# Two transformer blocks on eight cores: stack copies, value products and weight parts in another order and on other engines

## What was changed

1. Layer 2: the two copies of k's rounded rows into `k_stack` are issued by ScalarE, behind `k_high(1, 1)`, and no longer by SyncE. Layer 1 leaves them with SyncE.
2. Both layers: TensorE runs `rel_products(l, 0)`, `rel_products(l, 1)`, `v_products(l, 0)`, `v_products(l, 1)`.
3. Layer 1: w1's low part is VectorE's, one instruction ahead of `normalise(0, 0)` and one ahead of `normalise(0, 1)`.
4. Layer 1, first weights: ScalarE rounds the k weights ahead of the first `xn_hi` and the v weights ahead of its `k_stack` rows; GpSimd makes all three low parts, then `rel_weights`, then its `k_stack` rows; the copy `q_cols` goes from GpSimd to ScalarE.
5. The spread of the norm vectors is two matmuls into two banks, VectorE waits for each apart, and one filler fewer follows.

```diff
-FILL_FIRST, FILL_START, FILL_PADS, FILL_STACK, FILL_QUERY, FILL_NORM, FILL_SPLIT = 5, 3, 1, 6, 1, 8, 1
+FILL_FIRST, FILL_START, FILL_PADS, FILL_STACK, FILL_QUERY, FILL_NORM, FILL_SPLIT = 5, 2, 1, 6, 1, 8, 1
-        norm1_spread = C[:, 0:2 * D].rearrange("p (v d) -> p v d", d=D)
+        norm1_spread = [bank[:, 0:D] for bank in (C, DD)]
...
-                sp.wait_ge(s_khi, GROUPS * (l + 1))
                 if l == 0:
+                    sp.wait_ge(s_khi, GROUPS)
                     sp.wait_ge(s_krows, 2)
-                stack(k_stack, 0, HD, k_hi[:, :, :], s_dk)
-                stack(k_stack, 2, HD, k_hi[:, :, :], s_dk)
+                    for part in (0, 2):
+                        stack(sp, k_stack, part, HD, k_hi[:, :, :], s_dk)
...
                     pool.wait_ge(n_rstd[0], 1)
-                    qkv_weights_low(0)
-                    qkv_weights_low(1)
+                    for i in range(3):
+                        qkv_weights_low(i)
+                    rel_weights(0)
                     second_k_rows()
-                    rel_weights(0)
-                    qkv_weights_low(2)
-                    q_by_columns(0)
                     make_constants()
-                else:
-                    q_by_columns(l)
+                if l > 0:
+                    q_by_columns()
...
                     w1_high(0)
-                    first_w1_low()
...
+            def q_by_columns():
+                act.wait_ge(s_qf, GROUPS)
+                act.activation(q_cols[:, :, :].rearrange("p g (c r) -> p g c r", r=SIDE),
+                               q_full[:, :, :].rearrange("p g (r c) -> p g c r", c=SIDE), ACT.Copy).then_inc(s_qcols, 1)
...
             qkv_high(0)
+            qkv_high(1)
             for l in range(LAYERS):
                 high(0, l)
                 if l == 0:
-                    qkv_high(1)
+                    qkv_high(2)
                     first_k_rows()
-                    qkv_high(2)
...
                 k_high(l, 1)
+                if l == 0:
+                    q_by_columns()
+                else:
+                    act.wait_ge(s_khi, GROUPS * (l + 1))
+                    for part in (0, 2):
+                        stack(act, k_stack, part, HD, k_hi[:, :, :], s_dk)
                 rel_high(l, 0)
...
+            def w1_low(l, c):
+                dve.wait_ge(s_w1hi, l + 1)
+                dve.tensor_tensor(w1_lo[l][:, c, :], w1_in[l][:, c, :], w1_hi[l][:, c, :].bitcast(F32),
+                                  ALU.subtract).then_inc(s_w1lo, 1)
...
+                if first:
+                    dve.wait_ge(s_spread, 2)
                 dve.wait_ge(n_rstd[i], l + 1)
...
                 for g in range(QUADS):
+                    if l == 0 and g < 2:
+                        w1_low(0, g)
                     normalise(l, g)
...
-                pe.matmul(norm1_spread, ones[:, :], row_vectors[0][:, R_N1W:R_PROJ, :], start=True, stop=True).then_inc(s_spread, 1)
+                for at in (R_N1W, R_N1B):
+                    pe.matmul(norm1_spread[at], ones[:, :], row_vectors[0][:, at, :], start=True, stop=True).then_inc(s_spread, 1)
...
                 rel_products(l, 0)
+                rel_products(l, 1)
                 v_products(l, 0)
-                rel_products(l, 1)
                 v_products(l, 1)
```

More of the change, by code:

```diff
@@ L221, in rel_bank, with stack @@
             return rel_banks[w][0:GR, :].rearrange("p (g r c) -> p g r c" if w == 0 else "p (g c r) -> p g r c", g=GROUPS, c=SIDE)
+        def stack(engine, dst, part, count, src, done):
+            engine.dma_start(dst[rows_of(part, count), :, :].bitcast(F32), src.bitcast(F32)).then_inc(done, 16)
         block = ctx.enter_context(nc.Block())
@@ L251, in _ @@
             load_wp(0)
-            def stack(dst, part, count, src, done):
-                sp.dma_start(dst[rows_of(part, count), :, :].bitcast(F32), src.bitcast(F32)).then_inc(done, 16)
             for l in range(LAYERS):
@@ L260, in _ @@
                 sp.wait_ge(s_qhi, GROUPS * (l + 1))
-                stack(q_stack, 0, HD, q_hi[:, :, :], s_dq)
-                stack(q_stack, 1, HD, q_hi[:, :, :], s_dq)
-                sp.wait_ge(s_khi, GROUPS * (l + 1))
+                stack(sp, q_stack, 0, HD, q_hi[:, :, :], s_dq)
+                stack(sp, q_stack, 1, HD, q_hi[:, :, :], s_dq)
                 if l == 0:
+                    sp.wait_ge(s_khi, GROUPS)
                     sp.wait_ge(s_krows, 2)
-                stack(k_stack, 0, HD, k_hi[:, :, :], s_dk)
-                stack(k_stack, 2, HD, k_hi[:, :, :], s_dk)
+                    for part in (0, 2):
+                        stack(sp, k_stack, part, HD, k_hi[:, :, :], s_dk)
                 sp.wait_ge(s_qlo, l + 1)
-                stack(q_stack, 2, HD, q_lo[:, :, :], s_dql)
+                stack(sp, q_stack, 2, HD, q_lo[:, :, :], s_dql)
                 sp.wait_ge(s_klo, GROUPS * (l + 1))
-                stack(k_stack, 1, HD, k_lo[:, :, :], s_dkl)
+                stack(sp, k_stack, 1, HD, k_lo[:, :, :], s_dkl)
                 for w in range(2):
                     sp.wait_ge(s_rhi, 2 * l + w + 1)
-                    stack(q_stack, 3 + w, WS, rel_hi[:, w, :, :], s_drh[w])
+                    stack(sp, q_stack, 3 + w, WS, rel_hi[:, w, :, :], s_drh[w])
                     sp.wait_ge(s_rlo, 2 * l + w + 1)
-                    stack(q_stack, 5 + w, WS, rel_lo[:, w, :, :], s_drl[w])
+                    stack(sp, q_stack, 5 + w, WS, rel_lo[:, w, :, :], s_drl[w])
                 if l == 0:
@@ L342, in w1_high @@
                 pool.tensor_copy(w1_hi[l][:, :, :], w1_in[l][:, :, :]).then_inc(s_w1hi, 1)
-            def first_w1_low():
-                pool.wait_ge(s_w1hi, 1)
-                for c in range(2):
-                    pool.tensor_tensor(w1_lo[0][:, c, :], w1_in[0][:, c, :], w1_hi[0][:, c, :].bitcast(F32),
-                                       ALU.subtract).then_inc(s_w1lo, 1)
             edge, last = slice(0, 2 * WS), slice(2 * WS, PADT)
@@ L356, in by_edge @@
                 return t[:, :, edge].rearrange("p x (c r) -> p x r c", c=EDGE)
-            def q_by_columns(l):
-                pool.wait_ge(s_qf, GROUPS * (l + 1))
-                pool.wait_ge(s_rel, 2 * l)
+            def q_by_columns():
+                pool.wait_ge(s_qf, 2 * GROUPS)
+                pool.wait_ge(s_rel, 2)
                 pool.tensor_copy(q_cols[:, :, :].rearrange("p g (c r) -> p g c r", r=SIDE),
@@ L596, in _ @@
         def _(dve):
-            def next_w1_low():
-                dve.wait_ge(s_w1hi, 2)
-                for c in range(2):
-                    dve.tensor_tensor(w1_lo[1][:, c, :], w1_in[1][:, c, :], w1_hi[1][:, c, :].bitcast(F32),
-                                      ALU.subtract).then_inc(s_w1lo, 1)
+            def w1_low(l, c):
+                dve.wait_ge(s_w1hi, l + 1)
+                dve.tensor_tensor(w1_lo[l][:, c, :], w1_in[l][:, c, :], w1_hi[l][:, c, :].bitcast(F32),
+                                  ALU.subtract).then_inc(s_w1lo, 1)
             def next_qkv_weights_low():
@@ L612, in norm @@
                 first = i == 0 and l == 0
-                weight, bias = [norm1_spread[:, at, :] if first else vectors[l][:, 2 * (l + i - 1) + at, :] for at in range(2)]
+                weight, bias = [norm1_spread[at] if first else vectors[l][:, 2 * (l + i - 1) + at, :] for at in range(2)]
                 for a in range(TILES):
@@ L792, in _ @@
                     next_qkv_weights_low()
-                    next_w1_low()
+                    w1_low(1, 0)
+                    w1_low(1, 1)
             dve.wait_ge(s_f2, TILES * LAYERS - 1)
```

1 line of the change is left out of this document (added).

## The program it belongs to

```
xn   = layernorm(x) * w + b
win  = windows of 14 x 14 of xn, padded with zeros to 28 x 28     (four windows per image)
q,k,v = win @ qkv_w + qkv_b            (12 heads of 16 channels)
attn = (q * 16**-0.5) @ k.T + q @ Rh (by row distance) + q @ Rw (by column distance)
out  = softmax(attn) @ v @ proj_w + proj_b
x    = x + out                         (only the 16 x 16 real tokens are kept)
h    = gelu((layernorm(x) * w + b) @ fc1_w + fc1_b),   192 -> 768
x    = x + h @ fc2_w + fc2_b
```

## The kernel as it stood

| | us |
|---|---|
| median of 3 runs | 110.79 |
| the runs | 109.42 to 111.8 |
| the profiled execution's own time | 109.39 |
| span of its slowest core (core 1) | 107.6 |
| spans of its other cores | 105.8 to 107.4 |

### One profiled run, no edit

How to read it: one execution, slowest core, us unless ns; L and a number is a source line. 1 busy time by engine, 2 the same in 40 slices (tenths; PEclk the granted TensorE clock), 3 DMA queues, 4 the chain that set the end, 5 groups by cost and what they waited for, 6 DMA issues and landing times.

```text
span 107.6 us, 1909 instructions; the slowest of 8 cores (105.8 to 107.6 us)
## 1 busy us (share of the span) xinstructions
PE 96.0 (89%) x704; PEld 73.9 (69%) x704; DVE 62.1 (58%) x157; ACT 41.1 (38%) x92; POOL 35.4 (33%) x66
## 2 busy tenths in 40 slices
PE   6599699989992999989999699997999999989990
PEld 2135599757781685938995399964878766849990
DVE  2355652579997426587936645256998457663000
ACT  0709622321374256202671452312137657022411
POOL 7354994254298000029902043226320000020000
PEclk9999999999999669999999999999999999999999
DMA  2952388439999980000000006961000000000002
GB/s 46 229 171 47 101 273 239 136 87 302 201 164 197 348 308 24 0 3 0 6 0 0 0 0 209 261 182 49 0 0 0 0 6 0 0 3 0 0 0 73
DMA packets 6785, 9.86 MB, mean 92 GB/s; under 512 B 934, under 2 KB 4439, under 8 KB 6776
## 3 DMA queue, kind: packets, MB, share of 16 engines
q1 hardware_dynamic: 6342, 9.51, 32.1%
q10 hardware_dynamic: 434, 0.24, 1.4%
HBM read 5.76 MB, written 0.20 MB: 55 GB/s over the span
## 4 chain that ended last, share of the span: by engine, by line
issue 32%; PE 31%; DVE 13%; POOL 12%; DMA 6%; ACT 2%; SPq 1%; POOLq 1%; DVEq 0%
PE bank_cd L870 8%; DVE row_max L702 8%; PE bank_cd L1016 4%; POOL w_lo L347 3%; DMA q_stack<-rel_lo 3%; PE bank_g L801 3%; DMA row_vectors<-in_vectors 3%; PE bank_ab L801 3%; PE bank_h L807 3%; POOL w_hi L342 3%; PE bank_e L801 2%; POOL rel_heads L317 2%; PE bank_ab L815 2%; PE bank_h L801 2%; PE bank_cd L1024 2%
## 5 line engine op out<-in xcount | busy, mean ns | idle before, releaser
L807 PE MATMUL bank_h<-blank 128*128 128x512 bf16 x50 | 14.9, 423 | 1.0 <-DVE blank L754 1.0
L303 POOL TENSOR_TENSOR norm_rstd<-norm_var,minus_half 128x2 f32<-128x2 f32 x4 | 2.8, 699 | 32.2 <-DVE norm_var L622 32.2
L807 PEld LDWEIGHTS bank_h<-blank 128*128 128x128 bf16 x50 | 5.1, 105 | 6.7 <-issue 2.3
L481 ACT ACTIVATE xn_hi<-bank_ab 128x256 fp32r<-128x256 f32 x8 | 2.9, 383 | 15.8 <-PE bank_ab L815 15.7
L1016 PE MATMUL bank_cd<-w,hid 128*128 128x192 f32 x48 | 8.8, 326 | 0.0
L539 ACT ACTIVATE probs<-bank_e 128x480 f32<-128x480 f32 x10 | 5.7, 570 | 7.7 <-PE bank_e L945 7.7
L702 DVE TENSOR_REDUCE row_max<-bank_ab 128x4 f32<-128x1024 f32 x6 | 7.3, 1221 | 0.8 <-PE bank_ab L912 0.8
L1016 PEld LDWEIGHTS bank_cd<-w,hid 128*128 128x128 f32 x48 | 7.7, 190 | 0.0
L702 DVE TENSOR_REDUCE row_max<-bank_cd 128x4 f32<-128x1024 f32 x6 | 7.3, 1213 | 0.0
L667 DVE TENSOR_TENSOR rel_lo<-bank_cd,rel_hi 84x512 fp32r<-84x512 f32 x4 | 2.7, 687 | 6.6 <-ACT rel_hi L504 6.6
L941 PE MATMUL bank_e<-q_stack,k_stack 128*128 128x224 f32 (+1 forms) x20 | 5.8, 314 | 0.0
(11 more groups left out here) (209 smaller groups left out, 252.7 us busy)
## 6 DMA issues: line engine op xcount, KB each, us to landing
w_in<-in_fc_w SPq DMA_DIRECT2D x2, 768.0 KB, 7.4
qkv_in<-in_qkv_w SPq DMA_DIRECT2D x6, 192.0 KB, 7.2
w<-in_fc_w SPq DMA_DIRECT2D x2, 576.0 KB, 10.0
q_stack<-q_hi SPq DMA_DIRECT2D x4, 192.0 KB, 2.8
k_stack<-k_hi SPq DMA_DIRECT2D x4, 192.0 KB, 3.4
q_stack<-rel_hi SPq DMA_DIRECT2D x4, 168.0 KB
q_stack<-rel_lo SPq DMA_DIRECT2D x4, 168.0 KB
wp<-in_proj_w SPq DMA_DIRECT2D x2, 288.0 KB, 5.9
```

The lines of the kernel that those rows point to most:

```text
L481: act.activation(xn_hi[i][:, :, tok], norm_t[a][:, 0:TOK].rearrange("p (c t) -> p c t", c=2), ACT.Copy).then_inc(n_hi[i], 1)
L807: pe.matmul(bank[:, :], blank[:, :], blank[:, 0:1].broadcast_to([P, 512]), start=True, stop=True)
```

## Measured

Faster: a run takes 3.1% less time than it did.

The changed kernel takes 107.02 us in the median of 6 executions (105.94 to 108.8), against 110.23 for the kernel before in 6 executions (109.34 to 111.8). The ratio of the two is 0.969, 95% interval 0.961 to 0.976. The time lies 0.02 above the range.

The account below looks back on a forecast made before the run. TensorE was taken as busy nearly always, with its waits at four places what counts. 3.64 + 1.2 + 0.61 = 5.45 off 109.39 gave 103.9; adding half the 1.40 gap to the median gave 104.6 us, range 102.8 to 107.0.

Parts of the forecast that it names:

- w1's low part off GpSimd: Layer 1 behind the row maxima: removing TensorE's standing and the lower clock gains 3.69 us, less 0.05 for VectorE: 3.64.
- Rival 1: Layer 1 behind the row maxima: the lower clock comes anyway, so 1.7 us is not won: 106.3 us; chance 0.13.
- The start and the new order: Layer 1 up to the first row maxima: earlier weights, relative products and stack copies bring the maxima 1.2 us earlier.
- I take 1.2, since the slowest core need not be one with late inputs: Layer 1's first maxima: picks 1.2 us from a forecast gain of 0.9 to 1.4.
- gives nothing or costs up to 0.3: Layer 1's start, cores whose x comes early: the k weights' landing sets xn_hi, so no gain or up to 0.3 us lost.
- rival 3: Layer 1's start: TensorE stays at its lower level, 116.6 us if all that work runs at half speed; chance 0.04.
- if xn_hi waits for the k weights on the slowest core: Layer 1's start: a stated sign that the forecast is wrong; xn_hi was expected near 7.8 us.
- TensorE's fillers, now done shortly before 23, end near 21.5: Layer 1 ahead of the first scores: fillers end near 21.5 us, with the last stack copy landing at 21.4 to 22.1.
- I am wrong if the clock falls elsewhere: Any place other than layer 1's 0.50 stretch: a lower clock there was a stated sign that the forecast is wrong.
- k's copies by ScalarE and the order in layer 2: Layer 2 ahead of the first maxima: earlier issuing of the stack copies gains 0.61 us and no more.
- the last is issued near 69.8 and lands by 73.2: Layer 2's last stack copy: lands before TensorE's fillers end at 73.43 us, which then are late next.
- rival 2: Stack copies: DMA engines, not issuing, set the landing; layer 2 gives nothing, layer 1 half, 105.8 us; chance 0.14.

Follow-up runs that it names:

- w1_only: Kernel before with only w1's low part of layer 1 moved to VectorE, ahead of the first two quads; 106.68 us, ratio 0.963.
- k_by_sync: Changed kernel with k's two stack copies of layer 2 issued by SyncE again; 108.07 us, ratio 0.982.
- v_between: Changed kernel with the first tile's value products between the two relative sets again, in both layers; 107.49 us, ratio 0.969.
- fill_scores: Changed kernel with four more fillers ahead of layer 1's first scores and nothing else; 106.77 us, ratio 0.966.
- tiny_copies: Changed kernel with each of layer 2's ten stack copies cut to one row per head group, so results differ from the reference; 108.78 us in three executions.
- start_back: Changed kernel with k weights rounded behind the first xn_hi again and three fillers behind the spread again; 107.72 us, ratio 0.982.
- w1_kact: Kernel before with w1's low part by VectorE and k's two copies of layer 2 issued by ScalarE; 105.67 us, ratio 0.961.
- back_fill: Changed kernel with k weights behind the first xn_hi again, the start's third filler back, four more fillers before layer 1's first scores; 105.89 us, ratio 0.965.

## Looking back

### Why the prediction was right or wrong

**w1's low part off GpSimd: right.** Forecast 3.64 with 0.05 to pay. Measured 3.69 on the slowest core, and w1_only alone has the whole gain. VectorE's two instructions took 0.95 and 0.91 (0.96 forecast), the idle ahead of quad 2 took up the second, and with the idle TensorE gone from this place the lower clock behind it went too. Core 2 of the kernel before, which had the standing but kept its clock, took 20.59 us for the stage: so about 2.2 of the 3.7 is the standing and 1.5 the clock, for 2.01 and 1.7 in the prediction. Rival 1 (the lower clock comes anyway) fell for this place. The earlier trace rows against layer 2's had priced it to 0.05 us, since the same work stood there without the disturbance.

**The start and the new order: mis-sized, 1.2 forecast, -0.17 on the slowest core.** Two steps failed. The first is "I take 1.2, since the slowest core need not be one with late inputs". Core 1, the one the working had followed, did gain 1.1 us (23.75 to 22.64). But the prediction's own sentence on cores whose x comes early ("gives nothing or costs up to 0.3") described the cores that then became the slowest, and its cost was larger than 0.3. (What came otherwise was mostly the weights: against core 1, core 2's `xn` was 0.17 us earlier and its k weights, whose landing the working had read on one core, 0.63 later.) `xn_hi` waited for the k weights on core 2, TensorE stood for 0.64, and its q and k products ran at half rate, 4.15 us where core 1 took 2.80. So what rival 3 describes was there in part: it cost 1.35 us on its core, not 6.2 or more. The prediction had named "if xn_hi waits for the k weights on the slowest core" as what would prove it wrong, and it did. In the kernels with this start it is not rare: of the 40 cores profiled in after, k_by_sync, v_between, fill_scores and tiny_copies, 9 have 10 or more of 20 products with the long record; of the 40 cores of before, w1_only, start_back, w1_kact and back_fill none has more than 8. These counts point to the new start. That it does so by the standing ahead of the products is argued only. Of the 40 cores, 17 stand 0.6 us or more there, and 7 of those run slow, against 2 of the other 23; core 7 of k_by_sync stood 1.34 us and ran at full rate.

The second step is "TensorE's fillers, now done shortly before 23, end near 21.5". The landing forecast beside it, 21.4 to 22.1, held on core 1, whose scores waited for the last copy until 21.89. But core 1's relative products began 1.97 us earlier, not 1.34, and its fillers ended at 19.17 + 1.47 = 20.64. TensorE came 1.25 us early for a landing that had moved less, and the prediction put no price on that standing. On some cores of such kernels a lower clock follows it, from about 24 to 31 us. It costs 20.4 to 20.65 us where 18.37 is the rule, thus 2.0 to 2.3. "I am wrong if the clock falls elsewhere" was the sentence; it fell elsewhere. In the changed kernel's profiled execution no core shows this later fall, so it is no part of the stage by stage table. It is part of the 1.08 us between that execution (105.94) and the median, of which the forecast had allowed 0.7: 8 of the 48 cores in the six executions have a mean clock under 0.975, and one of eight is enough to set the time. Not all of these come from this change: the kernel before has 22 such cores in 232, and w1_only 7 in 48.

**k's copies by ScalarE and the order in layer 2: too large, by the time to landing.** Forecast 0.61 "and no more"; 0.49 in the mean by k_by_sync, none that can be told from chance by w1_kact, 0.01 on the slowest core against the kernel before. The step that failed is "the last is issued near 69.8 and lands by 73.2": it kept the 3.38 us to landing, and measured are 3.83 on core 2. That is rival 2, which had chance 0.14: counted from the first issue, the last copy left 0.45 earlier and landed no earlier, 9.93 us. tiny_copies shows 0.57 us that moving the rows still costs. ScalarE's issue price lay at the low end (1.52 us for two, against bounds of 1.22 and 2.44) and didn't hold up `rel_high`.

**The sum.** 109.39 - 5.45 = 103.9 was forecast in the profiled frame and 105.94 came. (The 0.07 us that it counted for a second weight load of the spread is shown by no run: the spread took 1.65 us in two parts as in one.) The missing 2.0 are 1.37 of the start, 0.60 of layer 2, and less than 0.1 elsewhere. The median then stood 1.08 above, not 0.7. Both terms that failed were taken near their favourable ends, although rivals 2 and 3 named what could take them. The direction was right and rests on the first term: w1_only alone has the whole measured gain.

**What remains open.** Why layer 2's copies take 0.38 us longer in w1_only than in the kernel before, and why some cores run the first products slow. And that the standing causes the later loss of the clock is not shown. For it: each of the five profiled cores with the loss in layer 1 had stood 1.48 us or more, and the kernels with fillers in both places have 1 low mean clock in 96 cores. Against it: cores with 1.52, 1.56 and 2.21 us of standing had none, w1_kact without new fillers has 2 in 56, and in tiny_copies four cores lost the clock in layer 2 without such a standing.

### What to carry to other kernels

Where several cores run the same program and the slowest counts, read the landing of every input on every core, and cost a step for the early and for the late ones: the gain is that of the core that loses. When work is moved ahead of a transfer, ask when the transfer lands, and if TensorE gets there first, count only the gain that the landing allows, and try fillers over its wait. A second issuing engine shortens only the issuing; look at the time from issue to landing before taking more.

### What the runs showed of the hardware that was not expected

- A window's granted clock can read 1.00 while the matmuls in it run slower: on core 2 from 10 to 12 us the records of a 256-column product are 0.41 us and start 0.21 apart, against 0.28 and 0.12 on core 1. Compare the records, not the clock row alone.
- A standing of 1.54 us of TensorE was followed, 2.4 us after its end and with TensorE busy again, by 6.8 us at 0.50, at a price of 2.3 us (k_by_sync, core 3); on core 1 of the same execution a standing of 1.52 us was not. With four fillers there (ten take 2.34 us) and two at the start the median was 105.14 us, without them 107.02.
- Two copies took 1.52 us to issue on ScalarE and two 1.30 on SyncE while both issued (core 2, layer 2), where the same two pairs took 1.22 and 1.28 us on SyncE alone (kernel before). So the second issuer hardly slowed SyncE, and ScalarE's own pair took 0.3 longer.
